# Decay rates formed inside the key stage, and key weights of all heads in one buffer

### What does this kernel compute?

```python
qkv = einsum('btc,dc->btd', x, W_qkv)
beta = sigmoid(einsum('btc,hc->bth', x, W_b))
dt = softplus(einsum('btc,hc->bth', x, W_a) + dt_bias)
decay = exp(-dt * exp(A_log))
xp = pad(qkv, ((0, 0), (KC - 1, 0), (0, 0)))
qkv_c = sum(xp[:, j:j + T, :] * conv_w[:, j] for j in range(KC))    # KC = 4
k = l2norm(qkv_c[..., QD:2 * QD].reshape(B, T, NK, DK))             # NK = 16 heads, DK = 128
...
def step(S, inp):
    q_t, k_t, v_t, b_t, d_t = inp
    dv = b_t[..., None] * (v_t - einsum('bhi,bhipj->bhpj', k_t, S))
    S = S * d_t[:, :, None, :, None] + einsum('bhi,bhpj->bhipj', k_t, dv)
    return S, einsum('bhi,bhipj->bhpj', q_t, S)
```

### Which lines change?

The block `decays` is taken out. Its instructions are put into the block `keys`: TensorE projects the rates ahead of the first two heads, sums the decays behind these, and turns the sums and betas behind the projection of head 2. Sums and betas lie in one buffer of 128 columns for each half of the tiles, so that four transposes of 128 x 128 take the place of sixteen of 128 x 32, one copy that of four, and four stores of the rows that of two. The key weights of all 16 heads have a buffer of their own that is loaded in four groups of four heads, the first group right behind the tokens. The loops over the heads are written out instead of run as loops of the engines' sequencers. Cut to its core:

```diff
+        W2 = 2 * NV
+        raw = k.ps[:, 6, :].rearrange("p (i n h) -> p i n h", n=2, h=NV)
+        sums = k.ps[:, 7, 0:TILES * NV]
...
         @block.sync
         def _(sp):
-            def head(m, e, h, first=False):
-                if not first:
-                    sp.wait_ge(conv_done, G * (h - 1))
-                sp.dma_start(wk[e][:], k.wk_d[bass.ds(h, 1)].rearrange("o p f -> (o p) f")).then_inc(loaded[e], 16)
-
...
             def store(m, e, h):
                 sp.wait_ge(conv_done, G * (h + 1))
-                sp.dma_start(k.kT_d[bass.ds(h, 1)].rearrange("o p f -> (o p) f"), kc[e][:]).then_inc(kT_stored[e], 16)
+                sp.dma_start(k.kT_d[h], kc[e][:]).then_inc(kT_stored[e], 16)
                 sp.wait_ge(gd_ready, GB * (h + 1))
-                sp.dma_start(k.gram_d[bass.ds(h, 1)].rearrange("o (i g) (s t) -> (o g s) i t", g=GB, t=BLK), gd[e][:]).then_inc(gd_stored[e], 16)
-
-            head(0, 0, 0, True)
-            head(0, 1, 1, True)
+                sp.dma_start(k.gram_d[h].rearrange("(i g) (s t) -> (g s) i t", g=GB, t=BLK), gd[e][:]).then_inc(gd_stored[e], 16)
+
...
+            for g in range(1, NK // KGROUP):
+                of_group = slice(g * KGROUP, (g + 1) * KGROUP)
+                sp.dma_start(wk[:, of_group], k.wk_d[of_group].rearrange("n p f -> p n f")).then_inc(k.wk_loaded[g], 16)
             for e in range(2):
                 sp.dma_start(k.wf[e][:], k.wf_d[e]).then_inc(k.wf_loaded[e], 16)
+            sp.wait_ge(rows_ready, 1)
+            for n, dst in enumerate((k.crow_d, k.brow_d)):
+                for half in range(2):
+                    at = (2 * n + half) * NV
+                    sp.dma_start(dst[:, half * BANK:(half + 1) * BANK], rows[at:at + NV, :]).then_inc(rows_stored, 16)
             for e in range(2):
-                head(1, e, 2 + e)
                 store(0, e, e)
             for e in range(2):
                 sp.wait_ge(gd_stored[e], 16)
+            sp.wait_ge(rows_stored, 64)
             inverse.load(sp, 0, 0)
-            with sp.Fori(1, NK // 2 - 1) as m:
+            for m in range(1, NK // 2):
                 for e in range(2):
-                    head(m + 1, e, 2 * m + 2 + e)
                     store(m, e, 2 * m + e)
-            for e in range(2):
-                store(NK // 2 - 1, e, NK - 2 + e)
             inverse.store(sp, 0)
             for e in range(2):
...
         def _(pe):
             def project(m, e, h):
-                pe.wait_ge(loaded[e], 16 * (m + 1))
+                if h % KGROUP == 0:
+                    pe.wait_ge(k.wk_loaded[h // KGROUP], 16)
                 for g in range(G):
-                    if not is_first(h, 2):
+                    if h >= 2:
                         pe.wait_ge(conv_done, G * (h - 2) + g + 1)
                     for c in range(KT):
-                        last = nc.tensor.matmul(k.ps[:, 2 * e + g, :], wk[e][:, c * DK:(c + 1) * DK], k.xT[:, c, g * BANK:(g + 1) * BANK],
+                        last = nc.tensor.matmul(k.ps[:, 2 * e + g, :], wk[:, h, c * DK:(c + 1) * DK], k.xT[:, c, g * BANK:(g + 1) * BANK],
                                                 start=c == 0, stop=c == KT - 1)
                     last.then_inc(projected, 1)
...
+            def project_rates():
+
+                pe.wait_ge(k.wba_loaded, 16)
+                for i in range(TILES):
+                    for c in range(KT):
+                        last = nc.tensor.matmul(raw[:, i].rearrange("p n h -> p (n h)"), k.xT[:, c, i * P:(i + 1) * P], k.wba[:, c, :],
+                                                start=c == 0, stop=c == KT - 1)
+                last.then_inc(raw_ready, 1)
+
+            def sum_decays():
+                pe.wait_ge(ld_ready, 1)
+                for i in range(TILES):
+                    out = sums[:, i * NV:(i + 1) * NV]
+                    last = nc.tensor.matmul(out, k.upto[:], ld[:, i, :], start=True, stop=i % 2 == 0)
+                    if i % 2:
+                        last = nc.tensor.matmul(out, k.ones[:], ld[:, i - 1, :], start=False, stop=True)
+                last.then_inc(summed, 1)
+
+            def turn_rows():
+
+                pe.wait_ge(ccol_ready, 1)
+                pe.wait_ge(beta_ready, 1)
+                for i in range(TILES // 2):
+                    last = nc.tensor.transpose(k.ps[:, 6, i * P:(i + 1) * P], k.both[:, i].rearrange("p s h -> p (s h)"), k.ident[:])
+                last.then_inc(turned, 1)
+
+            project_rates()
             project(0, 0, 0)
             project(0, 1, 1)
+            sum_decays()
             measure(0, 0, 0)
             project(1, 0, 2)
+            turn_rows()
             measure(0, 1, 1)
             project(1, 1, 3)
             measure(1, 0, 2)
-            with pe.Fori(2, NK // 2) as m:
+            for m in range(2, NK // 2):
                 project(m, 0, 2 * m)
                 measure(m - 1, 1, 2 * m - 1)
                 project(m, 1, 2 * m + 1)
...
+            act.wait_ge(k.alog_loaded, 16)
+            nc.scalar.activation(rate[:], k.alog[:], ACT.Exp).then_inc(rate_ready, 1)
+            act.wait_ge(raw_ready, 1)
+            nc.scalar.activation(eb[:], raw[:, :, 0, :], ACT.Exp, scale=-1.0).then_inc(eb_ready, 1)
+            act.wait_ge(mag_ready, 1)
+            nc.scalar.activation(soft[:], mag[:], ACT.Exp, scale=-1.0).then_inc(exp_ready, 1)
+            act.wait_ge(exp_ready, 1)
+            nc.scalar.activation(soft[:], soft[:], ACT.Ln, bias=1.0).then_inc(soft_ready, 1)
+            tap(0, 0, 0)
+            tap(0, 1, 1)
             rest(0, 0, 0)
-            for m in range(1, EARLY):
-                tap(m, 0, 2 * m)
-                rest(m - 1, 1, 2 * m - 1)
-                tap(m, 1, 2 * m + 1)
-                rest(m, 0, 2 * m)
-            inverse.scalar_exp(act, 0)
-            with act.Fori(EARLY, NK // 2) as m:
+            for m in range(1, NK // 2):
+                if m == EARLY:
+                    inverse.scalar_exp(act, 0)
...
+            def rates():
+
+                dve.wait_ge(k.dtb_loaded, 16)
+                dve.wait_ge(raw_ready, 1)
+                dve.wait_ge(eb_ready, 1)
+                nc.vector.tensor_tensor(a[:], raw[:, :, 1, :], k.dtb[:].unsqueeze(1).broadcast_to([P, TILES, NV]), ALU.add).then_inc(step.sem, step.one())
+                dve.wait_ge(step.sem, step.n)
+                nc.vector.scalar_tensor_tensor(out=mag[:], in0=a[:], scalar=-1.0, in1=a[:], op0=ALU.mult, op1=ALU.max).then_inc(mag_ready, 1)
+                nc.vector.tensor_scalar(eb[:], eb[:], 1.0, None, ALU.add).then_inc(step.sem, step.one())
+                dve.wait_ge(step.sem, step.n)
+                nc.vector.reciprocal(k.beta, eb[:].rearrange("p (s i) h -> p s i h", s=2)).then_inc(beta_ready, 1)
+                dve.wait_ge(soft_ready, 1)
+                nc.vector.scalar_tensor_tensor(out=soft[:], in0=a[:], scalar=0.0, in1=soft[:], op0=ALU.max, op1=ALU.add).then_inc(step.sem, step.one())
+                dve.wait_ge(step.sem, step.n)
+                dve.wait_ge(rate_ready, 1)
+                nc.vector.scalar_tensor_tensor(out=ld[:], in0=soft[:], scalar=-1.0, in1=rate[:].unsqueeze(1).broadcast_to([P, TILES, NV]),
+                                               op0=ALU.mult, op1=ALU.mult).then_inc(ld_ready, 1)
+
+            def columns():
+                dve.wait_ge(summed, 1)
+                nc.vector.tensor_copy(k.ccol, sums.rearrange("p (s i h) -> p s i h", s=2, h=NV)).then_inc(ccol_ready, 1)
+                nc.vector.tensor_scalar(k.ncol[:].rearrange("p n (v i) -> p i n v", v=PV), sums.rearrange("p (i n v) -> p i n v", i=TILES, v=PV), -1.0, None, ALU.mult)
+
+            def keep_rows():
+                dve.wait_ge(turned, 1)
+                nc.vector.tensor_copy(rows[:], k.ps[:, 6, :]).then_inc(rows_ready, 1)
 
             def pair(m):
                 convolve(m - 1, 1, 2 * m - 1)
+                if m == 1:
+                    keep_rows()
...
+            rates()
             convolve(0, 0, 0)
+            columns()
             dve.wait_ge(diag_ready, GB)
             for m in range(1, EARLY):
                 pair(m)
             inverse.vector_weights(dve, 0)
             inverse.vector_floor(dve, 0)
-            with dve.Fori(EARLY, NK // 2) as m:
+            for m in range(EARLY, NK // 2):
...
-            k.ccol, k.ncol, k.beta, k.w = sb("ccol", [P, TILES, NV]), sb("ncol", [P, NK, PV * TILES]), sb("beta", [P, TILES, NV]), sb("w", [P, TILES, NV])
+            k.both, k.ncol, k.w = sb("both", [P, TILES // 2, 4, NV]), sb("ncol", [P, NK, PV * TILES]), sb("w", [P, TILES, NV])
+            k.ccol, k.beta = (k.both[:].rearrange("p i s h -> p s i h")[:, 2 * n:2 * n + 2] for n in range(2))
...
+            k.wk = keys_only.enter_context(nc.sbuf_tensor("wk", [P, NK, KT * DK + TAPS], F32))
+            k.wk_loaded = [sem(f"wk_loaded{g}") for g in range(NK // KGROUP)]
...
                     load(sp, k.wba[:], d["wba"].rearrange("k p e -> p k e"), k.wba_loaded)
```

(65 more changed lines are left out.)

### What does the profiler show before the change?

One profiled execution on the slowest core, in us unless ns is written; L12 is line 12 of the kernel. 1 busy time (PEld: TensorE's weight loads), 2 busy tenths in 40 slices (PEclk: granted clock), 3 DMA queues, 4 the chain that ended last, 5 costly groups with the idle time before them and its releaser, 6 DMA issues. The chain is left out here.

```text
span 1667.8 us, 25654 instructions
## 1 busy us (share of the span) xinstructions
PE 1446.0 (87%) x9896; PEld 1001.7 (60%) x9896; DVE 1023.8 (61%) x1806; ACT 649.6 (39%) x1268; POOL 497.7 (30%) x777
## 2 busy tenths in 40 slices
PE   4896999999999999999999995699994685865877
PEld 3453667777777777777777773555553573454543
DVE  3686667666776667666776564423335634958994
ACT  1353554555445454555445541211111331624440
POOL 0083280743807528165282101000001110012220
PEclk7898999999999999999999998799997666777898
DMA  1445312233032220323113001330000000000000
GB/s 34 142 131 167 113 43 69 72 91 86 24 94 72 92 79 14 111 66 98 46 47 109 1 8 50 153 135 0 0 1 11 11 1 0 1 1 1 0 0 26
DMA packets 107460, 91.70 MB, mean 55 GB/s; under 512 B 86032, under 2 KB 92688, under 8 KB 104272
## 3 DMA queue, kind: packets, MB, share of 16 engines
q1 hardware_dynamic: 107344, 90.11, 17.8%
HBM read 69.62 MB, written 20.47 MB: 54 GB/s over the span
## 5 line engine op out<-in xcount | busy, mean ns | idle before, releaser
L1622 PE MATMUL ps<-xT,wf 128*128 128x512 f32 x640 | 312.3, 612 | 14.1 <-PEq L1254 8.3
L1150 DVE SCALAR_TENSOR_TENSOR hd_vT<-ps,wf,hd_vT 128x510 f32<-128x510 f32 (+2 forms) x192 | 143.2, 746 | 87.6 <-ACT hd_vT L1881 83.1
L1622 PEld LDWEIGHTS ps<-xT,wf 128*128 128x128 f32 x640 | 112.8, 194 | 113.0 <-issue 101.7
L2016 DVE SCALAR_TENSOR_TENSOR hd_bp<-ps,w,hd_E 128x512 f32<-128x512 f32 (+1 forms) x256 | 138.6, 609 | 24.4 <-issue 24.4
L1150 DVE SCALAR_TENSOR_TENSOR hd_kq<-ps,wf,hd_kq 128x510 f32<-128x510 f32 (+2 forms) x96 | 71.6, 746 | 95.0 <-ACT hd_kq L1875 92.7
L1707 PE MATMUL ps<-hd_wo,hd_gT 128*128 128x256 f32 x512 | 123.0, 383 | 7.1 <-DVE x L2068 6.9
L2068 DVE SCALAR_TENSOR_TENSOR x<-ps,hd_inv,x 128x256 f32<-128x256 f32 x256 | 105.8, 476 | 35.9 <-PE ps L1707 26.2
L1248 POOL TENSOR_TENSOR h_inv_inv<-h_inv_inv,h_inv_prod 128x31 f32<-128x31 f32 (+15 forms) x217 | 117.3, 541 | 17.0
L276 PE MATMUL ps<-xT,gate 128*128 128x512 f32 x256 | 115.2, 604 | 5.7 <-PEq L161 5.7
L1532 POOL TENSOR_SCALAR hd_floor<-hd_ms 128x16 f32<-128x16 f32 x16 | 5.2, 326 | 368.0 <-ACT hd_ms L1907 367.4
L1245 POOL TENSOR_TENSOR h_inv_prod<-h_inv_low,h_inv_inv 128x31 f32<-128x31 f32 (+15 forms) x217 | 106.1, 489 | 17.5
(11 more groups left out here) (280 smaller groups left out, 2974.6 us busy)
## 6 DMA issues: line engine op xcount, KB each, us to landing
hd_cbc<-crow_d SPq DMA_DIRECT2D x16, 1024.0 KB, 5.1
wf<-in_wf SPq DMA_DIRECT2D x16, 646.0 KB, 4.5
kT_d<-ks_kc SPq DMA_DIRECT2D x16, 512.0 KB, 3.0
hd_kq<-kT_d SPq DMA_DIRECT2D x16, 512.0 KB, 5.8
hd_Z<-invT_d SPq DMA_DIRECT2D x64, 64.0 KB, 3.1
hd_wo<-in_wo SPq DMA_DIRECT2D x16, 256.0 KB, 2.8
gate<-in_gate SPq DMA_DIRECT2D x1, 4096.0 KB, 15.1
h_inv_gram<-gram_d SPq DMA_DIRECT2D x28, 128.0 KB, 3.3
```

Of the source, the lines that this page charges most:

```text
L1150: done(n, nc.vector.scalar_tensor_tensor(out=acc[:, :, back:T], in0=raw[:, :, 0:T - back], scalar=taps[:, TAPS - 1 - back:TAPS - back], in ...
L1622: last = nc.tensor.matmul(k.ps[:, g, :], wf[e][:, at:at + P], k.xT[:, c, g * BANK:(g + 1) * BANK], start=c == 0, stop=c == KT - 1)
L2016: last = nc.vector.scalar_tensor_tensor(out=out[:, b, v], in0=k.ps[:, bank + c, 0:2 * n].rearrange("p (n t) -> p n t", n=2), scalar=col(k. ...
```

### What were the times without the change?

| | before |
|---|---|
| time, median of 3 (us) | 1672.73 (1672.66 to 1677.38) |
| the profiled execution's own time (us) | 1669.46 |
| its span (us) | 1667.8 |
| mean granted TensorE clock | 0.913 |
| TensorE (matmul) busy (us) | 1446.0 (87%) |
| VectorE busy (us) | 1023.8 (61%) |
| ScalarE busy (us) | 649.6 (39%) |
| GpSimd busy (us) | 497.7 (30%) |

### Did it help?

Change in run time: -1.7%.

The changed kernel takes 1643.08 us (median of 4, 1641.22 to 1645.52) against 1672.7 us before (median of 4, 1671.19 to 1677.38). The ratio is 0.9829 with a 95% interval of 0.9809 to 0.9849, so 25 to 32 us are gained.

A forecast was written before the change was run, and what follows sets the result against it. The prediction took a chain of short steps, not an engine, to bound the first stages, and VectorE mostly the key stage. Gains of 7.5 + 9.5 = 17 us gave 1656 us, range 1649 to 1664 us.

The forecast's parts named there:

- The direction: Whole kernel: the change makes it faster, chance 0.94, against 0.04 for the same and 0.02 for slower.
- 7.5 us are gained there: First two heads: head 2's convolution starts near 50 us instead of 57.3 us, about 7.5 us gained.
- The mechanism: Before head 2: the rows' stores go ahead of the first key store, which must land before head 2 can be copied.
- the way from log decays to copied rows: Start of key stage: 12.0 us before; fewer transposes and copies save perhaps 3 us, but a Gram step and projection intervene.
- 9.5 us from weights that are there in time: Later heads: waits of 3.9 and 2.3 us vanish, projections save 2.4 and 1.7 us; 10.3 us together, counted as 9.5 us.
- the written-out loops and the later stages count as nothing: Key-stage loops and all stages behind: no gain or loss was counted for either.

### Why was the prediction wrong?

The direction was right: the decays beside the first heads are the main cause. With only the decays moved into the key stage, loops and weight buffers as before, the kernel took 1648.93 us against 1673.89 us (ratio 0.9857, 0.9821 to 0.9893): 24 of the change's 28 to 30 us. Taken out of the whole change again, they cost 12 to 15 us. The two figures differ because the parts do not add up: the weights and the loops are worth 14 us without the decays' move and some 5 us with it, since both take away the same wait of some 4 us. From head 2's to head 4's convolution it was 16.4 us before, 12.3 us with the decays alone moved, 12.5 us with one weight buffer and written-out loops, and 12.1 us with the whole change. The rest of the difference is no more than the intervals of these figures, some 5 us to either side.

The whole change was forecast to gain 17 us and took 1643.08 us, below the range. One term was sized too small, one that was put at nothing was not nothing, and one came out at its number by luck. Point by point, by the two profiles (25.6 us in all):

- Forecast: the rows are ready at 44 to 46 us, head 2 is convolved from 50 us, and 7.5 us are gained there. Measured: the rows' copy ended at 40.2 us, head 2 began at 45.64 us instead of 58.04 us, and 12.4 us were gained. The mechanism held: head 2 did wait for the key store behind the rows' stores, 4.68 us by VectorE's row. The term was mis-sized because the way from log decays to copied rows, 12.0 us before, was taken to lose 3 us, and its own steps lost 7.3 us. The sums took 2.8 us (30.94 to 33.71 us) instead of 5.3 us: they had run at a granted clock of 0.50, and behind the projections of two heads they ran at 1.00. The turns and the copy took 1.3 us (38.84 to 40.17 us) instead of 6.1 us (32.51 to 38.61 us): four transposes at the full clock for sixteen at half of it, and one copy for four. Another 0.7 us is a misreading: 57.3 us is where head 1's convolution ended before, not where head 2's began.
- Forecast: 9.5 us from weights that are there in time. Measured: the stretch from head 2 to head 15 became 9.4 us shorter, but not by the weights; the number is luck. With the weights loaded head by head into two buffers again and all else as changed, the kernel took 1641.32 us, no longer than with one buffer. This step failed as an explanation: the wait for weights in the profile before was counted as if nothing else would end in its place. It stood in a chain with the loads for the inversion, for which the Gram blocks of head 1 have to be stored first. With the decays inside, the store of these blocks is issued 2.0 us behind the start of head 2's convolution (47.61 against 45.64 us), since TensorE makes them while head 2 waits; before it was 4.2 us (62.27 against 58.04 us). With the decays alone moved, the wait for head 4's weights was 1.7 us instead of 3.9 us, and the stretch 74.0 us instead of 81.2 us; written-out loops took off another 1.9 us, the one buffer 0.4 us.
- Without the decays' move the one buffer did matter: with written-out loops, 1661.34 us with two buffers, 1655.06 us with one. Its worth was taken from a profile in which nothing else had changed.
- Forecast: the written-out loops and the later stages count as nothing. This step failed outright. The kernel before with its loops written out took 1661.34 us against 1671.62 us, and on top of the decays' move they gave 7.6 us (1648.93 to 1641.32 us; 5 us by the ratios to the kernel before, which was run anew beside each). A part lies in the key stage: a head took 5.22 us instead of 5.44 us. The larger part lies behind it: from the heads' start to the end, three profiles of kernels with loops (and no padding) show 1512.0 to 1516.0 us, five without 1505.5 to 1508.2 us, at the same instructions. With thirty-one idle instructions on VectorE at the start of the kernel before, loops kept, that stretch took 1507.6 us in the one profile, and the time was 1666.23 us against 1670.57 us (ratio 0.9973, 0.9956 to 0.9990). So it does not take the removal of the loops, and the time shows as TensorE's clock: 0.70 instead of 0.66 in the windowed attention. That VectorE's later instructions stand elsewhere in its program is a possible reason; no run shows it, and how it would move the clock is open.
- Not seen: 1.7 us were lost at the end of the key stage, where the last Gram matrices ran at a granted clock of 0.50 (3.78 us instead of 2.05 us).

The sum of the two profiles is 12.4 + 9.4 - 1.7 + 5.5 = 25.6 us. The medians differ by 29.6 us; the other 4 us lie within the scatter of the kernel before, whose executions took 1662.26 to 1680.35 us.

### What carries over to other kernels?

A stage of short steps that wait for each other costs more than its idle time, when TensorE's clock falls in it: the sums ran at 0.50 here, and at 1.00 behind other matmuls, in half the time. So the steps that move are not to be sized by their rows of before. A wait that a row names is only worth its length if nothing else in its chain ends at the same time: before counting it, ask what would end last without it. When a change alters how many instructions an engine's program has, compare the later stages whose code is unchanged; if they differ, pad the program, and profile more than one execution, before giving the change itself the credit.

### What did the runs show of the hardware that was not expected?

Equal instructions took 137.3 to 137.5 us in the windowed attention in three profiles, 132.0 to 132.1 us in six others, whether the heads had begun at 133 us or at 158 us, and 135.8 us in a tenth; why they fall apart so is open. The Trainium skill ("TensorE: Matmul & The Clock Gate", "What's actually happening") says that the clock stands at one of two rates, half or full; the eight matmuls at 5.46 us (granted clock 0.50) and 2.82 us (1.00) agree. The same section of the Trainium skill says that the number of matmuls at the low rate differs from run to run of one kernel. At the kernel's start the trace fits that: the rates' projection took 4.58 and 5.63 us in the two profiles of the kernel before. In the windowed attention these two profiles took 137.44 and 137.45 us.

The wait ahead of VectorE's first instruction in the router was 2.92 to 3.30 us over the ten profiles, with the same code there. The Trainium skill ("Runtime: NRT & Kernel Launch", "Instruction fetch mechanics") says that an engine's instructions are fetched in blocks of 256, mostly hidden; whether such a fetch is behind these differences no run shows.
